# Attention1 opened with keys, weight quarters moved, low parts last, last stages in halves

## What was changed

The order of the steps: attention1 opens with the first keys in place of the first values; two score units start before the last values and queries; weights are split in quarters, spread over the first units, and most quarters stand ahead of the unit's exponential instead of behind it. At the experts, the layer norm, the turning and the gate go tile by tile. In several products (`low_last`) the matmuls that read the freshly written low part are issued last, with their own wait. In the first stage the added biases are put into X beside the matmul; the low part of the first weights is all GpSimd's. In attention1 the maximum is written already negated. In cross, queries, scores, exponential and turning go in parts; the query weights are loaded with their rows permuted, so that the residual stays in one order; in the router, only 64 rows are worked on, the top 8 are taken from the logits, the division is moved to the end, and the output leaves in halves. Ahead of the two turnings of the input, of the scores' turning in cross and of the weights' turning in the router, dummy matmuls (`warm`) are issued; their result is overwritten.

```diff
+FIRST = ("A", "w_gu", 0)
+
+
+WARMING = {"xT6": 12, "ct": 5, "xT7": 12, "rt": 8}
...
-    share = POOL_SHARE.get(array_of(load), 0.625)
+    share = 1 if load == FIRST else POOL_SHARE.get(array_of(load), 0.625)
...
-    return out + [("V", 0, 0), ("D", IT - 1), *followed(2, [[("Yadd", tt)] for tt in range(TT)])]
+    return out + [("K", 0, 0), ("D", IT - 1), *followed(2, [[("Yadd", tt)] for tt in range(TT)])]
...
-    out = [("begin",), ("V", 1, 0), ("V", 2, 0), *turned(2), ("V", 3, 0), ("K", 0, 0), *[("V", m, 0) for m in range(CT, KVT)],
-           *loaded("B", "w_o2", 0), ("K", 0, 1), ("q", 0, 0), ("q", 0, 1),
-           ("S", 0), ("S", 1), ("X", 0), ("R", 0), ("X", 1), ("R", 1), ("K", 1, 0)]
-    pieces = brought(("A", "w_q2", 1), 2)
+    def early(r):
+        return first[u][1] if u in first else pieces.pop(0) if pieces and r not in (2, 6) else []
+
+    def late(r):
+        return first[u][0] if u in first else pieces.pop(0) if pieces and r in (2, 6) else []
+
+    out = [("begin",), ("V", 0, 0), ("V", 1, 0), *turned(2), ("V", 2, 0), ("K", 0, 1), ("q", 0, 0), ("V", 3, 0), ("W", ("B", "w_o2", 0)),
+           ("S", 0), ("S", 1), ("X", 0), ("R", 0), ("X", 1), ("R", 1), ("V", CT, 0), ("q", 0, 1)]
+    out_parts = [split(("B", "w_o2", 0), 4)[i:i + 2] for i in range(0, 8, 2)]
+    query_parts = brought(("A", "w_q2", 1), 4)
+    first = {0: (query_parts[0], []), 1: (query_parts[2], query_parts[1]), 2: (out_parts[0], query_parts[3]),
+             3: ([], out_parts[1]), 4: ([], out_parts[2]), 5: ([], out_parts[3])}
+    pieces = []
+    beside = {0: [("V", CT + 1, 0)], 1: [("K", 1, 0)], 4: [("K", 1, 1)]}
     for u in range(units - 2):
         j, r = divmod(u, 8)
         more = j + 1 < GROUPS
-        out += [("S", u + 2), ("T", u), ("X", u + 2)]
+        out += [("S", u + 2), ("T", u), *early(r), ("X", u + 2)]
         if r == 0 and j:
...
-        if u == 0:
-            out += [("K", 1, 1)]
+        out += beside.get(u, [])
...
-        out += [*(pieces.pop(0) if pieces else []), ("R", u + 2)]
+        out += [*late(r), ("R", u + 2)]
 
     return out + [("W", ("B", "w_ex", 1)), ("W", ("A", "w_ex", 2)), ("T", units - 2), ("Wo", 0), ("T", units - 1), ("Wo", 1), ("PV", 2 * GROUPS - 1),
-                  *followed(3, [[("Wo", 2)], [("Wo", 3)]])]
+                  ("Wo", 2), ("bn", 3, 0), ("Wo", 3), ("xn", 3, 0), ("bn", 3, 1)]
 
...
-    out = [("begin",), *turned(3), *split(loads[1], 2), *[("E", 0, tt) for tt in range(TT)], *[("gate", tt) for tt in range(TT)]]
+    parts = split(loads[1], 2)
+    out = [("begin",), ("xnT", 0), ("xn", 3, 1), *parts[0:2], ("gate", 0), ("xnT", 1), *parts[2:], ("E", 0, 0), ("gate", 1), ("E", 0, 1)]
...
+                    if dram == "w_xq":
+
+                        for kt in range(KT):
+                            src = ins[dram][i].rearrange("(n r) (k d) -> k n r d", r=4, k=KT)[kt]
+                            sp.dma_start(raw[slot][kt * P // 4:kt * P // 4 + P // 4, :].rearrange("n (r d) -> n r d", r=4), src).then_inc(sem("dma_" + slot), 16)
+                    else:
+                        sp.dma_start(raw[slot][:, 0:n], ins[dram][i]).then_inc(sem("dma_" + slot), 16)
...
+            for half in range(2):
+                at = slice(half * (D // 2), half * (D // 2) + D // 2)
+                sp.wait_ge(sem("g_done"), c.at("g_done", half - 1))
+                sp.dma_start(out[:, at], X[0:OWN, 0, at]).then_inc(sem("dma_out"), 16)
+            sp.wait_ge(sem("dma_out"), 32)
...
+            def low_last(o, group, first_, ready, second_):
+
+                for i, (a, b) in enumerate(group):
+                    for j, (p, q) in enumerate(first_):
+                        nc.tensor.matmul(o, a[p], b[q], start=i + j == 0, stop=False)
+                pe.wait_ge(*ready)
+                p, q = second_
+                for i, (a, b) in enumerate(group):
+                    m = nc.tensor.matmul(o, a[p], b[q], start=False, stop=i == len(group) - 1)
+                return m
+
...
+            def warm(bank, n):
+
+                for _ in range(n):
+                    nc.tensor.matmul(bank, ones_bf[:, :], ones_bf[:, :].unsqueeze(1).to_broadcast([P, KT, P]), start=True, stop=True)
...
+                    if k == "xT" and block > 5:
+
+                        warm(t, WARMING["xT" + str(block)])
+                    pe.wait_ge(sem("xn"), c.at("xn", 0 if block == 3 else tt + 1 - tiles_of(block)))
...
+                        pe.wait_ge(sem("hi"), c.at("hi"))
+                        for which in range(2):
+                            group = [(over(w_, lambda t: t[:, kt * 2 * P + which * P:kt * 2 * P + which * P + P]), over(H, lambda h: h[:, kt, SC:KV]))
+                                     for kt in range(KT)]
+                            m = low_last(g[:, which * SQ:which * SQ + SQ], group, ((0, 0), (1, 0)), (sem("t_done"), c.at("t_done")), (0, 1))
+                        m.then_inc(sem("g_full"), 1)
+                        return
...
+                        pe.wait_ge(sem("hi"), inner_hi[0])
+                        a, b = inner[i % 2]
+                        for tt in range(TT):
+                            for part in range(2):
+                                nc.tensor.matmul(Y[tt], a[:, tt * P:tt * P + P], w_[part][:, :], start=False, stop=False)
+                        pe.wait_ge(sem("inner"), c.at("inner"))
+                        for tt in range(TT):
+                            nc.tensor.matmul(Y[tt], b[:, tt * P:tt * P + P], w_[0][:, :], start=False, stop=True).then_inc(sem("y_full"), 1)
+                        return
...
+                    pe.wait_ge(sem("hi"), out_hi[0])
                     g = bank_g()
-                    for h in range(2):
-                        at = (2 * half + h) * D
-                        m = mm3(g, over(OX, lambda t: t[:, half, h * SQ + tt * P:h * SQ + tt * P + P]),
-                                over(w_, lambda t: t[:, at:at + D]), h == 0, h == 1)
-                    m.then_inc(sem("g_full"), 1)
+                    group = [(over(OX, lambda t: t[:, half, h * SQ + tt * P:h * SQ + tt * P + P]),
+                              over(w_, lambda t: t[:, (2 * half + h) * D:(2 * half + h) * D + D])) for h in range(2)]
...
+                        m.then_inc(sem("cq_full"), 1)
...
+                    for half in range(2):
+                        for dt in range(KT):
+                            if half == 0:
+                                pe.wait_ge(sem("cq_done"), dt + 1)
+                            m = nc.tensor.matmul(SCORES[half], QC[:, dt, :], KC[:, dt, half * 2 * P:half * 2 * P + 2 * P], start=dt == 0, stop=dt == KT - 1)
+                        m.then_inc(sem("c_full"), 1)
...
+                    warm(t, WARMING["ct"])
+                    for half in range(2):
+                        t = bank_t(half)
+                        pe.wait_ge(sem("c_exp"), half + 1)
+                        for m_ in range(2):
+                            at = (2 * half + m_) * P
+                            m = nc.tensor.transpose(t[:, m_ * P:m_ * P + P], prob_c[:, at:at + P], ident[:, :])
+                        m.then_inc(sem("t_full"), 1)
...
-                    copy(prob_c[:, :], Y[1], ACT.Exp, bias=stat_c[:, 1:2], scale=D ** -0.5, accum_out=stat_c[:, 2:3])\
-                        .then_inc(sem("c_exp"), 1)
-                elif k == "ct":
-                    act.wait_ge(sem("t_full"), c.at("t_full", 1))
-                    copy(PC[:, :], T[c.even("t_full")], ACT.Copy).then_inc(sem("t_done"), 1)
+                    for half in range(2):
+                        copy(prob_c[:, half * 2 * P:half * 2 * P + 2 * P], SCORES[half], ACT.Exp, bias=stat_c[:, 2:3], accum_out=stat_c[:, 3 + half:4 + half])\
+                            .then_inc(sem("c_exp"), 1)
...
+                    if block == 2:
+                        nc.vector.reduce_max(nbias[:, u % 4:u % 4 + 1], S[u % 2], AX.X, negate=True).then_inc(sem("bias"), 1)
+                        return
...
-                    stt(q_tmp[:, :], G[c.even("g_full")], row_bias[:, tt:tt + 1], cz[:, :], ALU.add, ALU.add)\
-                        .then_inc(sem("g_done"), 1)
-                    dve.wait_ge(sem("g_done"), c.at("g_done", 1))
-                    chain(stt(X[:, tt, :], q_tmp[:, :], derived[:, 4:5], X[:, tt, :], ALU.mult, ALU.add))
+                    if tt:
+                        dve.wait_ge(sem("shifted"), 1)
+                    stt(X[:, tt, :], G[c.even("g_full")], derived[:, 4:5], X[:, tt, :], ALU.mult, ALU.add).then_inc(sem("g_done"), 1)
...
+                    chain(nc.vector.max(r_top[own, :], r_log[own, :]))
+                    ts(r_stat[own, 1:2], r_top[own, 0:1], -1.0, None, ALU.mult).then_inc(sem("r_bias"), 1)
...
+                    for half in range(2):
+                        at = slice(half * (D // 2), half * (D // 2) + D // 2)
+                        dve.wait_ge(sem("g_full"), c.at("g_full", half + 1))
```

(84 more changed lines are left out.)

118 lines of the change are left out of this document (56 added, 62 removed).

## What the kernel has to compute

```python
x = x + _L0_xattn_ref(_layernorm(x), ctx, ...)     # fake-quantised matmul with the context
x = x + _L0_ffn_ref(_layernorm(x), ...)            # silu(gate) * up, down
x = x + _L1_xattn_ref(_layernorm(x), ctx, ...)     # "attention1": 32 heads of 128, 4 kv heads, keys = context + latents (768)
x = x + _L1_ffn_ref(_layernorm(x), ...)            # "experts": top 2 of 8
x = x + _L2_xattn_ref(_layernorm(x), ctx, ...)     # "attention2": 8 kv heads, RMS-normed q and k
x = x + _L2_ffn_ref(_layernorm(x), ...)            # 4-bit weights
x = x + _L3_xattn_ref(_layernorm(x), ctx, ...)     # "cross": softmax(QK^T) ctx
x = x + _L3_ffn_ref(_layernorm(x), ...)            # "router": top 8 of 64 biases
```

## The kernel as it stood

| what | us |
|---|---|
| median of 3 runs (range) | 736.5 (735.51 to 804.62) |
| the profiled execution's own time | 735.77 |
| span of the slowest core in that profile | 734.0 |
| spans of the eight cores | 724.3 to 734.0 |
| TensorE busy (share of the span) | 663.9 (90%) |
| VectorE busy | 454.0 (62%) |
| ScalarE busy | 341.0 (46%) |
| GpSimd busy | 267.7 (36%) |

### Its profile

The page is one execution under the profiler, slowest core; times in us unless marked ns, Lnnn a source line. Parts: engine busy times, 40 slices in busy tenths (PEclk is TensorE's granted clock), DMA queues, the critical chain, the costliest instruction groups (busy, mean ns, idle before and its releaser), DMA issues.

```text
span 734.0 us, 10186 instructions; the slowest of 8 cores (724.3 to 734.0 us)
## 1 busy us (share of the span) xinstructions
PE 663.9 (90%) x3771; PEld 557.6 (76%) x3771; DVE 454.0 (62%) x864; ACT 341.0 (46%) x738; POOL 267.7 (36%) x236
## 2 busy tenths in 40 slices
PE   3699799999999999999998699998999999899874
PEld 1587688888888988898886487876887889769452
DVE  6567645577777777777775458724444439868513
ACT  3354525556565556566664234434765447410000
POOL 2297604334444344434443247402233335500000
PEclk9799999899999999999999899999999999999975
DMA  7454510301111112111202145205433446596600
GB/s 215 143 150 153 187 57 1 115 1 58 58 58 59 58 58 67 53 54 58 82 35 78 48 166 176 107 0 172 173 115 116 159 138 220 159 341 210 224 1 7
DMA packets 15121, 79.49 MB, mean 108 GB/s; under 512 B 2272, under 2 KB 2400, under 8 KB 7904
## 3 DMA queue, kind: packets, MB, share of 16 engines
q1 hardware_dynamic: 15072, 78.84, 31.9%
HBM read 78.70 MB, written 0.13 MB: 107 GB/s over the span
## 4 chain that ended last, share of the span: by engine, by line
PE 64%; DVE 14%; issue 8%; DMA 5%; ACT 5%; POOL 3%; SPq 0%; ACTq 0%; POOLq 0%; DVEq 0%
PE banks L715 17%; PE banks L717 17%; PE banks L716 17%; PE banks L908 6%; PE banks L866 3%; DMA scale<-in_scale_w 2%; DVE top L1385 2%; DMA raw_C<-in_w_k 1%; POOL w_B_lo L1550 1%; DVE w_dn_lo L1364 1%; DVE w_A_lo L1364 1%; PE banks L941 1%; DMA pk<-in_packed_w 1%; ACT w_A_hi L1115 1%; ACT w_B_hi L1115 1%
## 5 line engine op out<-in xcount | busy, mean ns | idle before, releaser
L1550 POOL TENSOR_TENSOR w_B_lo<-raw_B,w_B_hi 128x320 fp32r<-128x320 f32 (+4 forms) x55 | 89.1, 1627 | 88.1 <-ACT w_B_hi L1115 88.1
L1600 POOL TENSOR_SCALAR prob<-prob,rinv 128x768 f32<-128x768 f32 x80 | 72.4, 907 | 91.6 <-DVE rinv L1395 91.5
L1550 POOL TENSOR_TENSOR w_A_lo<-raw_A,w_A_hi 128x320 fp32r<-128x320 f32 (+3 forms) x45 | 61.6, 1372 | 97.4 <-ACT w_A_hi L1115 97.4
L1197 ACT ACTIVATE PT_hi<-banks 128x384 fp32r<-128x384 f32 x160 | 69.7, 488 | 32.1 <-PE banks L908 31.8
L1244 DVE TENSOR_TENSOR PT_lo<-banks,PT_hi 128x384 fp32r<-128x384 f32 x160 | 81.1, 548 | 0.8 <-ACT PT_hi L1197 0.8
L908 PE MATMUL banks<-ident,prob 128*128 128x128 f32 x480 | 68.2, 278 | 13.2 <-DVE PT_lo L1244 8.2
L1190 ACT ACTIVATE prob<-banks,nbias 128x768 f32<-128x768 f32 x64 | 57.8, 904 | 46.7 <-DVE nbias L1390 46.7
L1385 DVE TENSOR_REDUCE top<-banks 128x1 f32<-128x768 f32 x80 | 75.4, 942 | 1.5 <-PE banks L717 1.5
L908 PEld LDWEIGHTS banks<-ident,prob 128*128 128x128 f32 x480 | 53.8, 141 | 19.3 <-POOL prob L1600 11.7
L715 PE MATMUL banks<-KX_hi,QX_hi 128*128 128x512 f32 (+1 forms) x160 | 56.2, 351 | 0.0
L715 PE MATMUL banks<-H_hi,w_A_hi 128*128 128x256 f32 x176 | 53.0, 301 | 3.0 <-issue 1.5
(11 more groups left out here) (261 smaller groups left out, 1647.7 us busy)
## 6 DMA issues: line engine op xcount, KB each, us to landing
raw_B<-in_w_o SPq DMA_DIRECT2D x15, 1024.0 KB, 6.1
raw_A<-in_w_q SPq DMA_DIRECT2D x12, 1024.0 KB, 6.1
scale<-in_scale_w SPq DMA_DIRECT2D x6, 1024.0 KB, 12.6
raw_A<-in_w_ex SPq DMA_DIRECT2D x4, 1024.0 KB, 6.6
raw_B<-in_w_ex SPq DMA_DIRECT2D x4, 1024.0 KB, 5.9
raw_A<-in_w_gu SPq DMA_DIRECT2D x6, 512.0 KB, 4.3
raw_C<-in_w_k SPq DMA_DIRECT2D x3, 1024.0 KB, 8.3
raw_Q<-in_w_q SPq DMA_DIRECT2D x3, 1024.0 KB, 9.4
```

The lines of the kernel that those rows point to most:

```text
L1197: copy(turned_probs(block, u, 0, half), src, ACT.Copy).then_inc(sem("hi"), 1)
L1550: return nc.gpsimd.tensor_tensor(dst, src, f32(hi_), ALU.subtract)
L1600: nc.gpsimd.tensor_scalar(p[:, :], p[:, :], rinv[:, u % 4:u % 4 + 1], 1.0, ALU.mult, ALU.mult)\
```

## Timing with the edit

Change in run time: -3.5%.

The changed kernel's runs of 707.42 to 739.81 us have a median of 722.56; the kernel before, beside them, had 735.68. The ratio is 0.9648, with a 95% interval of 0.9616 to 0.968, so on the slowest core some 25.9 us are gone (735.68 x 0.0352) and the time is about 709.8 us. The median is higher than that because in some runs, the profiled one with its cores 2 and 3 among them, part of the cores had a lower granted clock and took longer; the ratio leaves these runs out, and what follows is read from cores 4 to 7 unless another core is named.

A forecast was written before the change was run, and what follows sets the result against it. TensorE was taken to bound the kernel, idle at the joints between stages and in the last two stages. The terms sum to 20.7 us saved, nearly all on the path that sets the end, giving 716 us, between 704 and 729.

The forecast's parts named there:

- The units of attention1: In attention1's units, the negated maximum shortens the chain of the units that bind: 2 us.
- the strongest way to end slower: In attention1, quarters ahead of the exponential hold it back 0.62 us each, 31 us in all; about 747 us; slower: 0.04.
- Entry to attention1: At the entry to attention1, keys first fill the 3.83 us wait for value weights and remove some half clock: 4 us.
- Opening of attention1: In attention1's opening, score units run while other matmuls fill the 2.08 us gap, plus about 2 of lost clock: 4 us.
- The experts: At the experts, half of TensorE's idle 6.08 us goes, and a little lost clock: 4 us.
- Cross and router: Cross's value matmuls gain 1.7 us if dummies hold the clock; halves, shorter choice and split output give some 3.5 more.
- The first stage: In the first stage, one of two VectorE sums per tile goes and hi products start earlier: 1.5 us.

## Looking back

### Why the prediction came out inside its range, and which steps missed

The forecast was 716 us (704 to 729), faster by over 2%; the kernel takes about 709.8. The main cause of the measured outcome, its largest single part, is the place of the weight quarters in attention1. A quarter is a piece of the next weights that the engines split into high and low parts between two units of 128 queries. Put ahead of the unit's exponential, with nothing else changed in the kernel before, the quarters gave a ratio of 0.9873, 9.3 us of the slowest core's 25.9, and on cores 4 to 7 10.4 of 31.0 us; put back behind it in the changed kernel, they cost 11.2 us there. Next come the last two stages with 9.8 us: 6.0 are left without the dummy matmuls, and 3.8 are the clock that the dummies hold. That the sum came near is in part luck, as its terms missed both ways: the units and the last stages gave 11.5 us more than was said, the entry to attention1 3.3 less, and a stage that was left out took time back.

- **The units of attention1, said 2 us: the step that failed.** They gave 8.9 us. The prediction took the negated maximum for the source, and quarters ahead of the exponential for a risk: 0.62 us each, 31 us in all, as the strongest way to end slower. Both were the wrong way round. With the negation an instruction of its own again the units took 1.1 us more; with the quarters moved alone they took 7.4 us less. The old place was the dear one: it put the quarter's low part, about 1 us on VectorE, ahead of the next reciprocal and maximum, and ScalarE waited 41 times in the units for that maximum, 40.8 us in all; now it waits 1.6 us. The gain is smaller than that wait, since TensorE was idle for only 8.9 us of the units, and now is for 1.3. The question that was not asked of the trace was what stands ahead of the maximum on VectorE.
- **Entry to attention1, said 4 us for keys first.** The stretch to attention1's layer norm gave 0.75 us. The prediction took 3.83 us for the wait for value weights; that is all of TensorE's idle time around it, and the wait was 3.0. To fill it brought nothing by itself. With the values first again, all eight cores had the wait of 3.0 us back; the two whose clock stayed at 1.00 behind it still reached attention1's unit 8 in 119.9 and 120.1 us from the first gate-and-up matmul, against 120.3 in the changed kernel, where the next product waits for 1.73 us in its stead. Cores 4 to 7, whose clock fell, took 122.4. So keys first are worth that clock, 2.1 us where it would fall.
- **Opening of attention1, said 4 us for score units that fill a gap.** It gave 5.55 us, but not by the new order of the units alone: with the quarters put back behind the exponentials and the new order kept, the opening was only 0.5 us shorter than before. The quarters moved alone gave 3.0 us there, as the granted clock went from 0.94 to 1.00. The two together give the rest; how they share it is open.
- **The experts, said 4 us for half of the idle time and a little clock.** 5.5 us. From attention1's last unit to the layer norm after the experts TensorE's idle time went from 6.7 to 3.9 us, about as said, and the granted clock from 0.93 to 0.97; the clock was the term sized too small. With the low parts waited for first again, 3.1 us came back, about half of it clock.
- **Cross and router, said 1.7 us for the clock that the dummies hold in the value matmuls, and 3.5 for halves and a shorter choice.** The value matmuls went from 5.37 to 3.67 us, the 1.7 of the forecast, but that number is luck: without the dummies they took 3.67 us as well, on all eight cores. What the dummies hold is the clock ahead of them and in the router. Without them cross's query matmuls took 6.35 us in place of 3.81 on core 5, and the router's granted clock was 0.52 in place of 0.96; over both stages that is 3.8 us. The shorter chain, with the value matmuls in it, was worth 6.0.
- **The first stage, said 1.5.** 2.07 us; no run takes it apart.
- **Left out: attention2 and the 4-bit feed-forward**, of which the change edits only the load of cross's query weights (four pieces in place of one), took 1.6 us more on the mean, and up to 10.2 us more on one core than on another. The slowest core won 25.9 us where the mean of cores 4 to 7 won 31.0.

The Trainium skill, "TensorE: Matmul & The Clock Gate", section "What's actually happening", has it that the throttled state is the default and that activity releases it. The trace agrees where activity is added: with 37 dummy matmuls and nothing else, the router's granted clock is 0.96 and not 0.52 (core 5).

Each of five parts was also put back alone: the quarters cost 11.2 us, the dummies 3.8, the low parts 4.0 (with 0.9 in the units), keys first 2.1, the negated maximum 1.3 (with 0.2 in the opening). They add up to 22.4 us of the 31.0. They were not tried together, so how far they overlap is open.

### What to carry to other kernels

When side work has to go into a chain that several engines share, look on each engine at what its piece stands ahead of. Here the dear piece was not the 0.62 us on ScalarE but the 1 us on VectorE, between one unit's exponential and the next maximum. Bound what a move can bring by the idle time of the engine that sets the pace (8.9 us on TensorE), and not by the wait that it removes on another engine (40.8 us on ScalarE) or by the length of the piece.

Ask of a wait whether the clock falls behind it: the same 3.0 us cost some 2 us on the cores where it fell and nothing on those where it did not. In a chain of short steps at the end of a kernel, price the clock over the whole stretch and not for the longest matmul alone, and leave the dummies out once to see where they pay.

### What the runs showed that was not expected

The program is the same on all cores, yet cores 4 to 7 of the changed kernel need very different times for attention2 and the 4-bit feed-forward: 219.5, 227.6, 226.4 and 217.4 us, worked out from their timelines; before, it was 222.9, 218.8, 218.8 and 223.8. In each pair (4 and 5, 6 and 7) one core is quick and the other is not. The same holds for cores 0 and 1 (219.1 and 226.5) and, in the changed kernel with the maximum negated by an instruction of its own, for all four pairs (217.6 and 228.4, 217.7 and 225.4, 229.3 and 218.2, 218.6 and 225.0).

The split load of cross's query weights is not what parts them: on core 5 it is issued at 656 us, and by then the cores are already apart. Up to the layer norm behind attention2, cores 4 to 7 take 185.5, 192.2, 190.4 and 183.4 us, and from there on 34.0 to 36.0.

TensorE's wait for weights of slot C in this stretch (in us in total, times, longest), on core 5 of the changed kernel, where it is its longest, and then on core 4:

```profile
PE banks L746 <- POOL w_C_lo L1647: 3.8, 1, 3.8
```

```profile
PE banks L746 <- POOL w_C_lo L1647: 1.2, 1, 1.2
```

Transfer of the key weights in this stretch (count, size, us to landing), on core 5 of the changed kernel, and then on core 4:

```profile
raw_C<-in_w_k SPq DMA_DIRECT2D x1, 1024.0 KB, 10.8
```

```profile
raw_C<-in_w_k SPq DMA_DIRECT2D x1, 1024.0 KB, 8.2
```

The slower core's key weights take 10.8 us to land and not 8.2, and TensorE waits 3.8 us and not 1.2 for weights of the same slot. The Trainium skill, "HBM Reference", section "Specifications (TRN2)", says that the two cores of a pair share their memory's bandwidth. No run here shows whether that makes the halves uneven, as none took one core of a pair away; why they differ, and why they lie further apart after the change, stays open.
